# A four-layer cross-attention kernel on eight cores: half batches in the second pass, and new folds and pairs in the first cross attention

**Trace summary.** The page is one execution under the profiler, slowest core; times in us unless marked ns, Lnnn a source line. Parts: engine busy times, 40 slices in busy tenths (PEclk is TensorE's granted clock), DMA queues, the critical chain, the costliest instruction groups (busy, mean ns, idle before and its releaser), DMA issues. The chain is left out here.

```text
span 2804.4 us, 26517 instructions; the slowest of 8 cores (2785.5 to 2804.4 us)
## 1 busy us (share of the span) xinstructions
PE 2280.0 (81%) x8556; PEld 869.1 (31%) x8620; DVE 1878.4 (67%) x2694; ACT 1744.4 (62%) x2689; POOL 414.8 (15%) x399
## 2 busy tenths in 40 slices
PE   6998992999999999957799798885439987686797
PEld 3455771111111111111134343343023563112444
DVE  1286333999999999967799797975961113573414
ACT  1222441999999999979999898982932021443302
POOL 1011003211112150000010100002920012001001
PEclk9999996555555555579999999997569956797697
DMA  5012001011011110011111112110150002102000
GB/s 148 17 40 86 28 1 53 28 47 36 22 49 38 45 38 27 34 22 41 37 32 32 47 38 49 36 36 19 56 161 14 0 0 91 38 20 84 26 0 10
DMA packets 61412, 113.91 MB, mean 41 GB/s; under 512 B 10013, under 2 KB 45917, under 8 KB 56253
## 3 DMA queue, kind: packets, MB, share of 16 engines
q1 hardware_dynamic: 61273, 112.21, 13.3%
HBM read 78.14 MB, written 26.12 MB: 37 GB/s over the span
## 5 line engine op out<-in xcount | busy, mean ns | idle before, releaser
L946 PE MATMUL s1m_ps_rows<-s1m_mks,s1m_mqs 48*128 48x512 bf16 x1280 | 658.9, 617 | 114.3 <-DMA s1m_mks<-ints 50.3
L957 DVE TENSOR_REDUCE s1r_ntops<-s1m_ps_rows 128x1 f32<-128x1024 f32 x640 | 724.1, 1205 | 33.8 <-PE s1m_ps_rows L946 33.8
L963 ACT ACTIVATE s1m_ps_rows<-s1m_ps_rows,s1r_ntops 128x1024 f32<-128x1024 f32 x640 | 696.4, 1088 | 39.3 <-DVE s1r_ntops L957 39.3
L1307 ACT ACTIVATE s1a_w<-s1a_ps_keys 128x1024 f32<-128x1024 f32 x640 | 594.2, 1117 | 50.5 <-PE s1a_ps_keys L1218 45.6
L1322 DVE TENSOR_SCALAR s1a_wq<-s1a_w 128x1024 bf16<-128x1024 f32 x640 | 436.1, 706 | 102.2 <-ACT s1a_w L1307 99.8
L1218 PE MATMUL s1a_ps_keys<-s_arena 128*128 128x512 bf16 x1218 | 364.0, 387 | 43.1 <-ACT s1a_w L1307 25.3
L946 PEld LDWEIGHTS s1m_ps_rows<-s1m_mks,s1m_mqs 48*128 48x128 bf16 x1280 | 82.9, 108 | 689.9 <-ACT s1m_ps_rows L963 617.1
L2586 DVE TENSOR_REDUCE s2a_halves<-s2a_ps_m 128x1 f32<-128x512 f32 x160 | 102.3, 685 | 81.5 <-PE s2a_ps_m L2473 80.4
L1232 PE MATMUL s1a_ps_z<-s1a_wq,s1a_vs 128*32 128x512 bf16 x1280 | 128.7, 393 | 32.5 <-DVE s1a_zs L1328 17.3
L1218 PEld LDWEIGHTS s1a_ps_keys<-s_arena 128*128 128x128 bf16 x1280 | 91.6, 98 | 196.7 <-ACT s1a_w L1307 116.1
L963 ACT ACTIVATION_READ_ACCUMULATOR s1m_ps_rows<-s1m_ps_rows,s1r_ntops 128x1 f32 x640 | 123.3, 193 | 0.0
(11 more groups left out here) (296 smaller groups left out, 3073.4 us busy)
## 6 DMA issues: line engine op xcount, KB each, us to landing
s_arena<-ints SPq DMA_DIRECT2D x40, 384.0 KB
ints<-s1m_stage SPq DMA_DIRECT2D x12, 768.0 KB, 16.9
s1m_mqs<-ints SPq DMA_DIRECT2D x20, 384.0 KB
s1m_mks<-ints SPq DMA_DIRECT2D x20, 384.0 KB
s1x_X<-in_x_dram SPq DMA_DIRECT2D x4, 1280.0 KB, 14.9
x<-s1x_X SPq DMA_DIRECT2D x4, 1280.0 KB, 10.2
s_arena<-s1a_zs SPq DMA_DIRECT2D x80, 64.0 KB, 2.8
exps<-k1s_e SPq DMA_DIRECT2D x8, 640.0 KB, 2.9
```

Of the source, the lines that this page charges most:

```text
L946: last = nc.tensor.matmul(ps[:, m % 4, c * 512:(c + 1) * 512], qs[n % 2][:, h, t * P:(t + 1) * P], ks[n % 2][:, h, c * 512:(c + 1) * 512], ...
L957: dve.tensor_reduce(ntops[:, m:m + 1], ps[:, m % 4, :], AX_X, ALU.max, negate=True).then_inc(topped, 1)
L963: act.activation(ps[:, m % 4, :], ps[:, m % 4, :], ACT.Exp, bias=ntops[:, m:m + 1], accum_out=sums[:, m:m + 1]).then_inc(exped, 1)
L1307: act.activation(w[:, n % 4, :], ps_s[:, n % SB, :], ACT.Exp).then_inc(exped, 1)
```

**Starting point.**

| | before |
|---|---|
| time, median of 3 runs | 2814.68 us (2810.89 to 2861.8) |
| the profiled execution: time | 2806.17 us |
| the profiled execution: span of the slowest core | 2804.4 us |
| PE busy | 2280.0 us (81%) |
| DVE busy | 1878.4 us (67%) |
| ACT busy | 1744.4 us (62%) |
| `layer0`, first to last matmul | 15.4 to about 259 us |
| `attend`, first to last exponential | about 1232 to 1872.6 us |

**Computes.**

```python
# layer 0: D = 320, 8 heads of 40, context 64 x 192, x is 4 x 1024 x 320
z_anat  = attend(q, anat @ w_k,      anat @ w_v)          # tokens 16..31
z_dis   = attend(q, dis @ w_k_dis,   dis @ w_v_dis)       # tokens 0..15
z_delta = attend(q, delta @ w_k_dis, delta @ w_v_dis)     # tokens 48..63
x = (0.5 * z_anat + 0.5 * z_dis + z_delta) @ w_out + b_out + x

# layer 1: 20 heads of 16
def attention(x, ctx, Wq, Wk, Wv, Wo, bo, heads):
    q, k, v = fq_sym(x @ Wq), fq_sym(ctx @ Wk), fq_sym(ctx @ Wv)
    w = fq_zero(softmax(q @ k.T * dh ** -0.5))            # per head, over all keys
    return (w @ v) @ Wo + bo
h = layer_norm(x, ln1_g, ln1_b)
x = x + attention(h, h, Wq1, Wk1, Wv1, Wo1, bo1, 20)
x = x + attention(layer_norm(x, ln2_g, ln2_b), ctx, Wq2, Wk2, Wv2, Wo2, bo2, 20)
```

**Modification.** In `layer0` the context projections are taken out. Keys and values of a pair of heads (80 rows) are laid out together, so that one fold has a contraction of 80 rows and 96 or 320 columns. In the loop, the scores of two tiles are made together, and the last 64 rows of both contractions lie in the two halves of the partitions. The loads of x and of the next stage's weights move from the setup into the loop.

```diff
-    c_loaded, made = st.sem("c_loaded"), st.sem("made")
+    made = st.sem("made")
     with nc.Block() as block:
-        @block.sync
-        def _(sp):
-            load_rows(sp, nc.ctxT, A["ctxT"], c_loaded, B * CK, CCHUNKS)
-            sp.wait_ge(c_loaded, 32)
...
+    wqT, wo = arena.sb([P, H2, DP]), arena.sb([P, H2, D])
     wkv = [arena.sb([P, 2, D]) for _ in range(4)]
-    kvT = arena.sb([P, 2, 3, G0, B, KG0])
-    kblk = arena.sb([P, 3, B, G0 * P])
-    vblk = arena.sb([P, 3, B, G0 * P])
-    wqk = arena.sb([P, 3, B, G0 * P])
+    kvT = arena.sb([P, 2, H2, G0, B * KG0])
+    kblk, vblk = arena.sb([P, H2, G0, B, HKEYS]), arena.sb([P, H2, G0, B, HKEYS])
+    wqk = arena.sb([P, 3, B, W0])
...
-    context = nc.context
-    context.place(A, st, Arena(nc.arena, arena.used))
...
+        shape = [HD, H2 * G0 * B, 2, KG0]
+        src = kvT[dims, which].rearrange("p j g n -> p (j g n)").rearrange("p (m k) -> p m k", k=KG0).unsqueeze(2).broadcast_to(shape)
+        mask = nc.mask40[dims].unsqueeze(1).unsqueeze(3).broadcast_to(shape)
+        dst = blk[dims].rearrange("p j g b n -> p (j g b n)").rearrange("p (m a k) -> p m a k", a=2, k=KG0)
         return eng.tensor_tensor(dst, src, mask, ALU.mult)
+    FOLDS = [("k", b, m) for b in range(B) for m in range(3)] + [("v", b, g) for b in range(B) for g in range(G0)]
...
-            context.load(sp)
+            load_rows(sp, nc.ctxT, A["ctxT"], c_loaded, B * CK, CCHUNKS)
             for i in range(4):
-                load_rows(sp, wkv[i], A["L0_" + names[i]], w_loaded, D, CCHUNKS)
-            load_rows(sp, wqT, A["L0_w_qT"], w_loaded, D)
-            load_rows(sp, wo, A["L0_w_out"], w_loaded, D)
-            sp.dma_start(bo[:], A["L0_b_out"].partition_broadcast(P)).then_inc(w_loaded, 16)
-            for q in range(4):
-                sp.dma_start(nc.X[:, 8 * q:8 * q + 8, :],
-                             A["x"][8 * q * P:8 * (q + 1) * P].rearrange("(t p) d -> p t d", p=P)
-                             ).then_inc(x_loaded, 16)
-            following.load(sp)
-            sp.wait_ge(w_loaded, 13 * 16)
+                load_rows(sp, wkv[i], A["L0_" + names[i]], w_loaded[i], D, CCHUNKS)
+            sp.dma_start(wqT[dims, :, 0:D], A["L0_w_qT"].rearrange("(j p) n -> p j n", p=HD)).then_inc(q_loaded, 16)
+            sp.dma_start(wqT[dims, :, D:DP], A["L0_w_qT"][:, 2 * P:D].rearrange("(j p) n -> p j n", p=HD)).then_inc(q_loaded, 16)
+            sp.dma_start(wo[dims], A["L0_w_out"].rearrange("(j p) n -> p j n", p=HD)).then_inc(o_loaded, 16)
+            sp.dma_start(bo[:], A["L0_b_out"].partition_broadcast(P)).then_inc(o_loaded, 16)
+            sp.wait_ge(o_loaded, 32)
...
-            context.double(pool)
-            pool.wait_ge(copied, len(context.JOBS) + 12)
-            for g in range(G0):
-                for c in range(3):
-                    spread_heads(pool, vblk, 1, g, c, slice(0, H0)).then_inc(v_blocked, 1)
-            context.round_largest(pool)
+            pool.memset(nc.ctxT[64:P, 1, :], 0.0).then_inc(padded, 1)
+            for i in range(4):
+                pool.memset(wkv[i][64:P, 1, :], 0.0).then_inc(padded, 1)
+            pool.wait_ge(copied, 4)
+            spread_heads(pool, vblk, 1).then_inc(v_blocked, 1)
...
-            pe.wait_ge(context.loaded, context.total)
-            pe.wait_ge(context.doubled, 2)
-            n = 0
-            for job in context.JOBS:
-                if n >= 4:
-                    pe.wait_ge(copied, n - 3)
-                context.products(job, ring[:, n % 4, :]).then_inc(projected, 1)
-                n += 1
...
             for i in range(4):
-                for m, (f, rows) in enumerate(CHUNKS):
-                    pe.wait_ge(copied, n - 3)
-                    for c, (_, kc) in enumerate(CCHUNKS):
-                        tokens = nc.ctxT[0:kc, c, :].rearrange("p (b a k) -> p a b k", b=B, k=KG0)[:, token_blocks[i % 2]]
-                        last = nc.tensor.matmul(in_groups(ring[0:rows, n % 4], i), wkv[i][0:kc, c, f:f + rows], tokens,
-                                                start=c == 0, stop=c == 1)
-                    last.then_inc(projected, 1)
...
-            pe.wait_ge(k_blocked, 9)
-            for b in range(B):
-                for m, (f, rows) in enumerate(CHUNKS):
-                    pe.wait_ge(copied, n - 3)
-                    for c, (_, kc) in enumerate(CHUNKS):
-                        last = nc.tensor.matmul(by_head(ring[0:rows, n % 4, 0:G0 * P])[:, :, heads[c]], wqT[0:kc, c, f:f + rows],
-                                                by_head(kblk[0:kc, c, b, :])[:, :, heads[c]], start=c == 0, stop=c == 2)
-                    last.then_inc(projected, 1)
-                    n += 1
...
+                n = groups[i % 2].stop - groups[i % 2].start
+                pe.wait_ge(w_loaded[i], 32)
+                for j in range(H2):
+                    out = ring[dims, i, j * P:j * P + n * B * KG0].rearrange("p (g b k) -> p g b k", g=n, b=B)
+                    for c in range(2):
+                        tokens = nc.ctxT[:, c, :].rearrange("p (b a k) -> p a b k", b=B, k=KG0)[:, token_blocks[i % 2]]
+                        last = nc.tensor.matmul(out, wkv[i][:, c, j * HD:(j + 1) * HD], tokens, start=c == 0, stop=c == 1)
+                last.then_inc(projected, 1)
+            pe.wait_ge(q_loaded, 32)
+            for f, (what, b, m) in enumerate(FOLDS):
+                n = 4 + f
+                pe.wait_ge(copied, n - 3)
+                if f == 0:
+                    pe.wait_ge(k_blocked, 1)
+                if f == 3 * B:
+                    pe.wait_ge(v_blocked, 1)
+                    pe.wait_ge(o_loaded, 32)
+                for j in range(H2):
+                    if what == "k":
+                        out = ring[:, n % 4, 0:W0].rearrange("p (g h) -> p g h", g=G0)[:, :, j * HKEYS:(j + 1) * HKEYS]
+                        last = nc.tensor.matmul(out, wqT[dims, j, m * P:(m + 1) * P], kblk[dims, j, :, b, :], start=True, stop=True)
+                    else:
+                        last = nc.tensor.matmul(ring[j * HKEYS:(j + 1) * HKEYS, n % 4, 0:D], vblk[dims, j, m, b, :], wo[dims, j, :],
+                                                start=True, stop=True)
+                last.then_inc(projected, 1)
...
```

```diff
+    xT, xT_rest = arena.sb([P, 2, 2, 2 * P]), arena.sb([P, 2, P])
+    e = arena.sb([P, 4, W0])
...
+            def load_x(q):
+                sp.dma_start(nc.X[:, q * TB:(q + 1) * TB, :], A["x"][q * S:(q + 1) * S].rearrange("(t p) d -> p t d", p=P)
+                             ).then_inc(x_loaded[q], 16)
+            for k in range(PAIRS):
+                j = k % 2
+                if k >= 2:
+                    sp.wait_ge(scored, k - 1)
+                cols = A["xT"][:, k * 2 * P:(k + 1) * 2 * P]
+                sp.dma_start(xT[:, j], cols[0:2 * P].rearrange("(c p) n -> p c n", p=P)).then_inc(xT_loaded[j], 16)
+                for i in range(2):
+                    sp.dma_start(xT_rest[64 * i:64 * i + 64, j, :], cols[2 * P:D, i * P:(i + 1) * P]).then_inc(xT_loaded[j], 16)
+                if k == 1:
+                    load_x(0)
+                    load_x(1)
+                    following.load(sp)
+                if k == 2:
+                    load_x(2)
+                    load_x(3)
...
+            def scores(k):
+                j = k % 2
+                pe.wait_ge(xT_loaded[j], 48 * (k // 2) + 48)
+                if k >= 2:
+                    pe.wait_ge(centred, 2 * k - 2)
+                b = 2 * k // TB
+                for i in range(2):
+                    for c in range(2):
+                        nc.tensor.matmul(ps_s[:, 2 * j + i, 0:W0], xT[:, j, c, i * P:(i + 1) * P], wqk[:, c, b, :],
+                                         start=c == 0, stop=False)
+                for i in range(2):
+                    r = slice(64 * i, 64 * i + 64)
+                    last = nc.tensor.matmul(ps_s[:, 2 * j + i, 0:W0], xT_rest[r, j, :], wqk[r, 2, b, :], start=False, stop=True)
                 last.then_inc(scored, 1)
...
+            for n in range(NT + 4):
+                if 0 <= n - 3 < NT:
+                    turn(n - 3)
+                if n < NT and n % 2 == 0:
+                    scores(n // 2)
+                if n >= 4:
+                    out(n - 4)
...
```

```diff
-    src = parts.rearrange("r (g d a) s -> r g d (a s)", d=DH, a=GH)[:, g]
-    rows = stack[first * DH:(first + r) * DH, :, :].rearrange("p a s -> p (a s)")
-    sp.dma_start(rows, src).then_inc(loaded, 16)
+    src = parts.rearrange("r (g d a) s -> r g d a s", d=DH, a=GH)[:, g]
+    sp.dma_start(stack[first * DH:(first + r) * DH, :, :], src).then_inc(loaded, 16)
...
-    U = 2 * TB
+    HT = TB // 2
+    HB = 2 * B
+    NU, U = HB * GB, TB
     STEPS = GB * U
-    OUT, OUT_GAP = 7, 3
+    OUT, OUT_GAP = 6, 3
     STAT = OUT + 4
-    HALF = TB // 2
-    ROOTS = [STAT + OUT_GAP * (HALF * r + HALF - 1) + 1 for r in range(2)]
-    TURN, TURN_GAP = OUT + 3 * TB + 1, 6
```

(208 more changed lines are left out.)

370 lines of the change are left out of this document (166 added, 204 removed).

**Forecast.** TensorE was taken to bound setup and tile loop, with VectorE limiting the loop's gain, and ScalarE the second pass. 40 + 5 + 16 saved, 19 added, some 42 us net, perhaps 5 more: 2814.7 - 47 = 2768 us, between 2742 and 2795.

**Effect.** Slower: a run takes 6.2% more time than it did.

The changed kernel takes 2986.24 us in the median of 4 runs (2979.29 to 2993.89), against 2812.78 us for the kernel before (median of 4 runs). The ratio is 1.0623, with a 95% interval of 1.0587 to 1.066: slower, by some 173 us.

What follows compares the result with a forecast made beforehand.

Steps and rivals of the forecast that it cites:

- second pass: Exponentials beside tile work: ScalarE sets the pace; 6 - 5 + 18 = 19 us added.
- more tile work: Exponential steps of the second pass: four more tiles beside them cost 6 us.
- moved projections: Context projections, now beside the exponentials: 13 of 29.6 us TensorE work shows, plus 5 us for loads and partition reduction.
- earlier stores: Stores of the second pass, issued sooner: may give 5 us back.
- keys that arrive late: Second pass: reloaded keys late in each of the 40 units, named only within the 2830 us case.
- strongest way to the other side: Moved projections stop ScalarE fully, loads of x stall the loop, reloaded keys come late: 2830 us; no chance of its own.
- setup of the first cross attention: Before the tile loop, where TensorE works almost alone: 40 us less, 29.6 us of it from projections taken out.
- tile loop: First cross attention: shared score contractions save some 8 us for 32 tiles, 3 us back for colliding loads of x.
- earlier first matmul: Start of the setup: the first matmul waits for fewer loads, about 6 us gained.
- perhaps 5 more: Folds of the setup: their side-by-side columns might save another 5 us beyond the net 42 us.
- more and smaller key and value matmuls: Setup: a cost set against the gains from paired heads and the earlier start; no size of its own.
- From the first normalised tile to the last copied one: After the last step of the second pass: 4 tiles take half of the 31 us of 8, 16 us less.

**Why the prediction was wrong.**

The prediction was 2768 us, between 2742 and 2795 us. The kernel took 2986.24 us. One step failed and carried the sign, and others were mis-sized.

The step that failed is the second pass. The prediction took ScalarE as its pace there and added 19 us for more tile work, for the moved projections and for their loads, with 5 us back from "earlier stores". It put the wait for the reloaded keys at nothing: it named keys that arrive late only as part of the strongest way to the other side, at 2830 us, and gave no duration of a load for it. Measured, the second pass grew by 278.3 us, from 639.8 to 918.1 us between the first and the last exponential. **The main cause is the load of queries and keys that each unit of 8 steps needs: in the unit read from the trace it takes 12.9 us from its first issue to its use and is issued 10.6 us after the first scores of a unit that needs some 16 us, and so 37 of the 38 units that are loaded during the pass wait for it, 6.4 us on average; with 8.7 us at the start TensorE waits 244.9 us in all.** Halving the unit halved the time in which a load can hide but left the keys, 384 of the 576 KB, as they were, since the keys are loaded anew for each half. Before, a unit was twice as long and TensorE waited 10.7 us, once, at the start of the stage.

That this is the cause and no symptom was shown by taking it away in two independent ways. With the queries and the keys each loaded by three DMAs of 16 rows in place of one, the wait fell to 28.9 us, the second pass to 652.4 us and the kernel to 2715.39 us. With a third pair of buffers, so that the unchanged slow loads start a unit earlier, no unit behind the first waited, the second pass took 635.5 us and the kernel 2702.66 us. With the load issued ahead of the stores, as the kernel before had it, the wait was 75.5 us and the kernel took 2840.35 us. The last two times are of one execution each. The order of the stores, which the prediction counted as a gain of 5 us, cost 156.6 us of the second pass (918.1 us against 761.5 us), since the four stores take 2.7 us of SyncE's time and wait for a copy that comes only after the next unit has begun, and the load stood behind them.

Why the load is slow: its outermost dimension has size three, it ran at some 58 GB/s on average (at most 98 GB/s in 0.5 us) with three packets under way and mostly 0.1 to 0.2 of 16 engines busy, and cut into DMAs of 16 rows the same bytes took 4.8 us in place of 10.3 us, at up to 340 GB/s with up to 19 packets under way. One DMA with another dimension outermost was not tried. The rule that the Trainium skill gives for this on the page "DMA: Bandwidth & Descriptors" (section "Why a DMA increments its semaphore by 16 and not by 1") makes it 3 engines, and the packets under way in both traces agree. The prediction could have had this from the trace of the kernel before, where a load of 768 KB kept the queues busy for some 16 us, with three packets or fewer under way once the stores beside it were done. There it cost nothing, because the unit lasted some 30 us and the load was issued ahead of the stores.

The lower granted clock of the second pass, 0.82 in place of 0.97, is a consequence. TensorE stood still for some 6 us in each unit, and behind such a wait the clock was 0.50 for 4.8 us before it came back to 0.99. In the kernels without that wait the clock was 0.99 and 1.00, with 0.92 where the wait was 2 us. It has a price of its own: TensorE's waits for loads grew by 234.2 us (244.9 against 10.7 us), the second pass by 278.3 us. How the other 44.1 us divide between the slow restarts and the added work is not measured; with the loads cut in three, 12.6 us of growth were left in all.

Right in kind but mis-sized: the setup of the first cross attention. It was put at 40 us less and gave 79.0 us (the tile loop began at 38.90 us in place of 117.88 us). By the timelines, 29.6 us are the projections that were taken out and 6.8 us the earlier first matmul, both about as predicted. The rest was put at 4 us, with "perhaps 5 more" for folds side by side, and gave 42.5 us: keys and values with their spreading 13.6 us, the key folds 11.8 us, and the value folds with what follows up to the loop 17.1 us. The prediction counted operations and expected "more and smaller key and value matmuls" to eat much of it. But the 96 instructions of the value folds took 6.67 us, 0.07 us each, where 72 had taken 24.15 us, 0.34 us each, all of 320 columns: four of the new ones lie in different columns of the array, and four take 0.28 us together, less than one of the old ones, so they run side by side.

In the tile loop 5 us were predicted (8 less 3) and 3.6 us measured. A pair of tiles did fall from 8.5 to 7.5 us, but between 49.7 and 60.8 us TensorE worked for 0.9 us only, 5.33 us of the pause being its wait for tiles whose load stood behind those of x and of weights. The setup and the loop make 82.6 of the 86.2 us that were gained ahead of the first pass; the other 3.6 us were not looked into.

The moved projections cost about half of what was predicted. With the loads cut in three, the first 80 exponentials, beside which they are made, take about 82 us, and at the 173 exponentials in 158 us of the kernel before without tile work they would take 73 us, so 9 us show; the prediction had 18 us with the loads and the reduction. It took over the 29.6 us of the setup as their work, but the same 60 instructions kept TensorE busy for 16.5 us in the second pass, and the reduction held VectorE up for 0.3 us only. From the first normalised tile to the last copied one 16 us less were predicted, and it was 14.4 us (16.7 against 31.1 us); with what lies between the last exponential and that tile, 18.7 us less were measured.

With the late loads taken out, the parts come to some 92 us less (86.2 and 18.7 saved, 12.6 added in the second pass), and the kernel with the loads cut in three took 2715.39 us against 2810.29 us of the kernel before beside it, 95 us less. The rest of the change did more than was predicted; the late loads alone turned it into a loss.

**What to carry to other kernels.**

When a unit of work is made smaller, list what does not shrink with it. A load that was hidden behind a long unit has to be held, issue and queue included, against the new unit, and its duration read from the trace even where nobody waited for it before. A DMA share of 0.1 beside a wait for DMA can mean a load on few engines: look at its outermost dimension, cut it so that this is 16, as here, or start it one buffer earlier. And the work of a stage may take another time where it is moved to. Last, the order of issues on a queue is part of the schedule, since what is needed last should not go first.

**What the runs showed of the hardware that was not expected.**

- A load of 576 KB by DMAs whose outermost dimension is 3 took 10.3 us to move with three packets under way (58 GB/s on average, at most 98 GB/s in 0.5 us), and as DMAs of 16 rows 4.8 us with up to 19 (125 GB/s, at most 340 GB/s). Six issues took 3.64 us in place of 1.56 us for two, and were still well worth it.
- Behind the wait of 6.05 us for a load TensorE was granted half its clock: 0.50 for 4.8 us, and 0.99 in the 12 us after those.
- Matmul instructions of 80 rows by 32 columns into four column groups took 0.07 us each with 320 columns of f32 data, where 128 by 128 ones took 0.34 us each. Instructions of 64-row contractions in the two halves of the array took 0.92 us for four with 384 columns, 0.23 us each, where full ones in the same loop take 0.34 us each (2.75 us for eight).
- After the change the first eight instructions of 384 columns behind a pause of 4 to 5 us took 5.49 us and 5.15 us, at a granted clock of 0.50 and 0.54, and later ones 2.75 us at 1.00.
- In the kernel before, the f32 matmuls from 15 to 45 us took 2.1 ns a column (16 of 320 columns in 10.98 us) and those of the tile loop 1.0 ns (6 of 384 columns in 2.29 us). The windows give 1.00 and 0.99 as granted clock, but the first clock record of that trace comes at 76.8 us, so the 1.00 is no reading. That TensorE had half its clock there would fit the factor of two, and the 29.6 us that became 16.5 us in the second pass; no run here shows it.
